# The high part of the projections' weights made by ScalarE instead of VectorE, with the weights' parts and the late batches' parts at other steps

**Profile.** The page is one execution under the profiler, slowest core; times in us unless marked ns, Lnnn a source line. Parts: engine busy times, 40 slices in busy tenths (PEclk is TensorE's granted clock), DMA queues, the critical chain, the costliest instruction groups (busy, mean ns, idle before and its releaser), DMA issues. The chain is left out here.

```text
span 3276.6 us, 80722 instructions
## 1 busy us (share of the span) xinstructions
PE 3079.7 (94%) x29936; PEld 2732.0 (83%) x29936; DVE 2650.9 (81%) x5117; ACT 2531.3 (77%) x7059; POOL 2082.8 (64%) x1536
## 2 busy tenths in 40 slices
PE   5898886689999999999999999999999999999997
PEld 4666663479998999989999989999899998999996
DVE  3379888988789888788888898878988878888884
ACT  2787884478787888888888878888788887888784
POOL 5347644766666666666666676667676767666661
PEclk7889896799999999999999999999999999999998
DMA  3111100110001000001100011000100000100000
GB/s 128 58 35 59 48 4 23 33 32 8 2 2 37 26 22 2 2 21 33 31 2 2 11 34 39 2 2 2 37 26 22 2 2 21 33 30 8 8 5 27
DMA packets 27780, 75.04 MB, mean 23 GB/s; under 512 B 4120, under 2 KB 9848, under 8 KB 27256
## 3 DMA queue, kind: packets, MB, share of 16 engines
q1 hardware_dynamic: 22224, 52.63, 5.1%
q0 software_dynamic: 4864, 16.78, 1.6%
q10 hardware_dynamic: 304, 0.47, 0.1%
HBM read 65.68 MB, written 4.19 MB: 21 GB/s over the span
## 5 line engine op out<-in xcount | busy, mean ns | idle before, releaser
L1596 POOL TENSOR_TENSOR turned<-by_cos,turned 128x512 f32<-128x512 f32 x384 | 494.8, 1289 | 823.0 <-DVE turned L2129 822.8
L1600 POOL TENSOR_TENSOR rnorm<-norm,half 128x8 f32<-128x8 f32 x384 | 786.6, 2048 | 0.0
L1903 ACT ACTIVATE prob<-ps_s,ebias,rnorm 128x128 f32<-128x128 f32 x1536 | 681.0, 456 | 64.9 <-DVE ebias L2150 64.2
L2143 DVE TENSOR_REDUCE negmax<-ps_s 128x8 f32<-128x1024 f32 x192 | 234.9, 1224 | 284.0 <-PE ps_s L1710 283.9
L1912 ACT ACTIVATE prob_t<-ps_t 128x512 f32<-128x512 f32 x384 | 229.7, 598 | 224.2 <-PE ps_t L1719 219.4
L2158 DVE TENSOR_TENSOR prob<-prob,rinv 128x512 f32<-128x512 f32 x384 | 376.8, 981 | 13.1
L1654 PE MATMUL ps_qk<-w_hi,x_hi 128*128 128x512 f32 x768 | 336.4, 438 | 34.0 <-DVE turned L2129 27.4
L1799 PE MATMUL ps_f<-hid_hi,w_hi 128*128 128x256 f32 (+1 forms) x1056 | 309.0, 293 | 5.6 <-DVE hid_lo L2204 5.6
L1903 ACT ACTIVATION_READ_ACCUMULATOR prob<-ps_s,ebias,rnorm 128x1 f32 x1536 | 312.3, 203 | 0.0
L1654 PE MATMUL ps_qk<-w_lo,x_hi 128*128 128x512 f32 x768 | 305.5, 398 | 0.0
L1654 PE MATMUL ps_qk<-w_hi,x_lo 128*128 128x512 f32 x768 | 305.1, 397 | 0.0
(11 more groups left out here) (289 smaller groups left out, 9780.9 us busy)
## 6 DMA issues: line engine op xcount, KB each, us to landing
w_raw<-in_w_qkv SPq DMA_DIRECT2D x24, 768.0 KB, 4.8
w_raw<-in_w SPq DMA_DIRECT2D x12, 693.0 KB, 4.1
w_raw<-in_w_o SPq DMA_DIRECT2D x12, 512.0 KB, 3.5
w_raw<-in_w SPq DMA_DIRECT2D x6, 768.0 KB, 4.4
x_tok<-in_x SPq DMA_DIRECT2D x8, 256.0 KB, 2.7
kept<-x_t SPq DMA_DIRECT2D x8, 256.0 KB, 2.0
w_raw<-kept SPq DMA_DIRECT2D x8, 256.0 KB, 3.1
out<-rows_out SPq DMA_DIRECT2D x8, 256.0 KB, 2.9
```

The lines of the kernel that those rows point to most:

```text
L1596: G.tensor_tensor(turned[:, k, :], by_cos[:, :], turned[:, k, :], ALU.add).then_inc(s["turned"], 1)
L1600: G.tensor_tensor(rnorm[:, i % RR, :], norm2[:, k, :], half[:, :], ALU.pow).then_inc(s["rnorm"], 1)
L1903: last = A.activation(prob[:, k, h, :], half_bank(h % 2, k)[:, T(h // 2)], ACT.Exp, bias=ebias[:, i // NU % 2, k, h:h + 1], scale=rnorm[:, ...
L2143: V.tensor_reduce(negmax[:, k, :, :].rearrange("p u (c o) -> p o u c", o=2), ps_s[:, :, :].rearrange("p o (u c k) -> p o u c k", u=NU, c=2 ...
```

**Starting point.**

- time, median of 3 runs: 3277.29 us (3274.79 to 3278.84)
- the profiled execution's own time / its span: 3278.03 us / 3276.6 us
- granted TensorE clock, mean: 0.965 of full speed
- busy: TensorE matmul: 3079.7 us, 94%
- busy: VectorE: 2650.9 us, 81%
- busy: ScalarE: 2531.3 us, 77%
- busy: GpSimd: 2082.8 us, 64%

**Task.**

```python
x = x + attn(cond(x, ...), ...)          # the front
x = x + ffn(cond2(x, cond_512, ...), ...)   # cond2: end of the front; ffn: the six layers

def cond2(x, s, ...):
    kx = modulated_linear(x, s, ...).reshape(B, N, 16, 16)
    A = softmax(einsum('bnhd,bnjd->bnhj', kx, kx) / 4)          # among the heads of a token
    return modulated_linear(einsum('bnhj,bnjd->bnhd', A, kx).reshape(B, N, F), s, ...)

for i in range(6):                       # DEPTH
    # attn_layer: 16 heads of 64, windows of 64 tokens that look one window back
    q, k, v = split(shift_tokens(x) @ Wqkv[i], 3)
    q, k = l2norm(q) * q_scale[i], l2norm(k) * k_scale[i]
    q, k = rotary(q), rotary(k)
    x = local_attention(q, k, v) @ Wo[i] + x
    # ffn_layer
    xn = layer_norm(shift_tokens(x), ln_g[i], ln_b[i])
    a, gate = split(xn @ W1[i] + b1[i], 2)
    x = a * gelu(gate) @ W2[i] + b2[i] + x
```

**Patch.** The copy that makes the high part of a `w_qkv` group moves from VectorE (in `split_wqkv`, one after the other with the subtraction) to ScalarE (`w_qkv_high`, a new part); VectorE keeps the subtraction. The steps of the weights' parts and of the late batches' parts on VectorE, ScalarE, GpSimd and TensorE change, and their places within a step. The parts that recur every unit, group and pass keep their steps and their order among each other on each engine.

| part of the weights (step in the layer) | before | after |
|---|---|---|
| `w_qkv` group 0: high / low | VectorE -2 / VectorE -2 | ScalarE -5 / VectorE -3 |
| `w_qkv` group 1: high / low | 1 / 1 | 1 / 1 |
| `w_qkv` group 2: high / low | 4 / 4 | 3 / 3 |
| `w_qkv` group 3: high / low | 5 / 5 | 4 / 5 |
| `w_o` piece 0: high / low | 9 / 9 | 9 / 11 |
| `w_o` piece 1: high / low | 10 / 12 | 13 / 13 |
| `w_1` piece 0: high / low | 16 / 17 | 15 / 17 |
| `w_1` piece 1: high / low | 18 / 19 | 18 / 18 |
| `w_2`: high / low | 20 / 22 | 20 / 21 |

(Group 0 of layer 0 is split ahead of the steps, as before.)

```diff
+        def w_qkv_high(layer, g):
+            A.wait_ge(s["dma_raw"], 16 * (RAW * layer + g + 1))
+            if layer:
+                A.wait_ge(s["v"], B * UNITS * layer - UNITS + 2 * g + 2)
+            A.activation(w_hi[:, :, g, :].bitcast(F32R), w_raw.ap(), ACT.Copy).then_inc(s["w_hi"], 1)
...
+        w_qkv_high(0, 0)
         A.wait_ge(s["lset"], 6)
         for t in range(STEPS):
...
+            for i in units(t, 4):
+                soften(i)
+            for layer in layers(t, 18):
+                w1_high(layer, 1)
+            for layer in layers(t, 1):
+                w_qkv_high(layer, 1)
...
+            for layer in layers(t, 3):
+                w_qkv_high(layer, 2)
...
+            for layer in layers(t, -5, 1):
+                w_qkv_high(layer, 0)
             for c in lates(t, 3, 3):
                 heads_out(c)
             for i in units(t, 0):
                 project(i)
             for i in units(t, 5):
                 flip_prob(i)
...
+            for layer in layers(t, 4):
+                w_qkv_high(layer, 3)
...
         def split_wqkv(layer, g):                    # VectorE
-            V.wait_ge(s["dma_raw"], 16 * (RAW * layer + g + 1))
-            if layer:
-                V.wait_ge(s["v"], B * UNITS * layer - UNITS + 2 * g + 2)
-            V.tensor_copy(w_hi[:, :, g, :].bitcast(F32R), w_raw.ap()).then_inc(s["w_hi"], 1)
             V.wait_ge(s["w_hi"], NG * layer + g + 1)
             V.tensor_tensor(w_lo[:, :, g, :].bitcast(F32R), w_raw.ap(), w_hi[:, :, g, :], ALU.subtract
                             ).then_inc(s["w_lo"], 1)
```

More of the change, by code:

```diff
@@ L1606, in pool @@
         for t in range(STEPS):
-            for c in lates(t, 14):
-                head_out(c, 1, 2)
+            for c in lates(t, 1):
+                turn_k(c)
+            for c in lates(t, 8):
+                head_out(c, 0, 3)
+            for c in lates(t, 1, 2):
+                head_out(c, 1, 0)
             for i in units(t, 3):
                 rotated(i)
[L1611 to L1616, removed]
+            for c in lates(t, 7):
+                head_out(c, 0, 2)
+            for c in lates(t, 0, 2):
+                head_out(c, 0, 2)
+            for c in lates(t, 3, 2):
+                head_out(c, 1, 1)
             for c in lates(t, 6):
                 head_out(c, 0, 1)
[L1619 to L1632, removed]
             for c in lates(t, 5):
                 head_out(c, 0, 0)
-            for c in lates(t, 2, 2):
+            for c in lates(t, 0, 2):
+                head_out(c, 0, 3)
+            for c in lates(t, 11):
+                head_out(c, 1, 0)
+            for c in lates(t, 3, 2):
                 head_out(c, 1, 2)
@@ L1638, in pool @@
                 hidden_lo(q, 0)
+            for c in lates(t, 12):
+                head_out(c, 1, 2)
+            for c in lates(t, 4, 2):
+                head_out(c, 1, 3)
+            for c in lates(t, 14):
+                head_out(c, 1, 3)
+            for c in lates(t, 11):
+                head_out(c, 1, 1)
             for q in passes(t, 20):
@@ L1642, in pool @@
                 hidden_lo(q, 1)
-            for c in lates(t, 11):
-                head_out(c, 1, 1)
     def pe():
@@ L1821, in pe @@
                 w_2_mm(q, 0)
[L1822 to L1827, removed]
             for q in passes(t, 20):
                 hidden_mm(q, 1)
[L1830 to L1833, removed]
             for q in passes(t, 27):
@@ L1837, in pe @@
                 flip_qk(i)
+            for c in lates(t, 14):
+                heads_out(c)
+            for c in lates(t, 0, 3):
+                flip_heads(c)
             for q in passes(t, 19):
                 rstd_row_mm(q)
+            for c in lates(t, 2, 3):
+                heads_out(c)
             for q in passes(t, 18):
@@ L1849, in pe @@
                 score(r)
+            for c in lates(t, 8, 2):
+                heads_out(c)
             for i in units(t, 5):
@@ L1853, in pe @@
                 mean_mm(q)
-            for c in lates(t, 13):
-                flip_heads(c)
             for q in passes(t, 14):
@@ L1861, in pe @@
                 hidden_mm(q, 3)
+            for c in lates(t, 4, 2):
+                flip_heads(c)
             for q in passes(t, 21):
                 hidden_mm(q, 4)
+            for c in lates(t, 13):
+                flip_heads(c)
             for q in passes(t, 20):
@@ L1982, in hidden_hi @@
             A.activation(hid_hi[:, cut, :].bitcast(F32R), gate[:, cut, :], ACT.Copy).then_inc(s["hid_hi"], 1)
+        w_qkv_high(0, 0)
         A.wait_ge(s["lset"], 6)
         for t in range(STEPS):
-            for c in lates(t, 14):
-                flip_heads(c)
+            for i in units(t, 4):
[4 more added lines that the diff above has]
+                w_qkv_high(layer, 1)
+            for c in lates(t, 2, 3):
+                flip_heads(c)
+            for c in lates(t, 2):
+                head_mirror(c, 0)
+            for q in passes(t, 20):
+                hidden_read(q, 0)
+            for c in lates(t, 3):
+                head_exp(c, 0)
+            for i in units(t, 2):
+                flip_qk(i)
+            for c in lates(t, 7):
+                head_mirror(c, 1)
+            for q in passes(t, 23):
+                hidden_hi(q, 0)
+            for layer in layers(t, 3):
+                w_qkv_high(layer, 2)
+            for q in passes(t, 19):
+                linear_hi(q)
             for c in lates(t, 15):
                 heads_out(c)
[L1990 to L2005, removed]
+            for layer in layers(t, 13):
+                w_o_high(layer, 1)
+            for r in groups(t, 8):
+                attend(r)
             for c in lates(t, 7):
                 head_exp(c, 1)
-            for r in groups(t, 8):
-                attend(r)
             for q in passes(t, 21):
@@ L2013, in act @@
                 hidden_read(q, 2)
-            for c in lates(t, 1, 3):
+            for c in lates(t, 7, 2):
                 flip_heads(c)
-            for layer in layers(t, 9):
-                w_o_high(layer, 0)
+            for layer in layers(t, 15):
+                w1_high(layer, 0)
             for q in passes(t, 22):
                 gelu(q, 0)
-            for c in lates(t, 2):
-                head_exp(c, 0)
             for q in passes(t, 25):
                 hidden_hi(q, 1)
+            for layer in layers(t, -5, 1):
+                w_qkv_high(layer, 0)
+            for c in lates(t, 3, 3):
+                heads_out(c)
             for i in units(t, 0):
@@ L2041, in act @@
                 w2_high(layer)
+            for layer in layers(t, 9):
+                w_o_high(layer, 0)
             for q in passes(t, 22):
                 gelu(q, 1)
+            for c in lates(t, 9, 2):
+                heads_out(c)
+            for c in lates(t, 13):
+                flip_heads(c)
     def dve():
@@ L2247, in dve @@
         for t in range(STEPS):
+            for c in lates(t, 0, 2):
+                head_out(c, 0, 0)
+            for c in lates(t, 5):
+                head_out(c, 0, 0)
+            for q in passes(t, 0):
+                take_x(q)
+            for q in passes(t, 23):
+                hidden_read(q, 5)
+            for c in lates(t, 6):
+                head_out(c, 0, 1)
+            for c in lates(t, 3):
+                head_prod(c, 1, 0)
+            for c in lates(t, 5):
+                head_prod(c, 1, 2)
@@ new lines, in dve @@
+            for r in groups(t, 4):
+                soften(r)
+            for i in units(t, 1):
+                rotate(i)
+            for c in lates(t, 7):
+                head_scores(c, 1, 3)
+            for layer in layers(t, 21):
+                w2_low(layer)
+            for c in lates(t, 2, 2):
+                head_out(c, 1, 0)
+            for q in passes(t, 16):
+                add_x(q)
+            for c in lates(t, 2):
+                head_prod(c, 0, 3)
+            for c in lates(t, 9):
+                head_out(c, 0, 3)
@@ L2248, in dve @@
+            for c in lates(t, 8):
+                head_weights(c, 1)
+            for c in lates(t, 2):
+                head_scores(c, 0, 2)
+            for c in lates(t, 4, 2):
+                head_out(c, 1, 3)
             for c in lates(t, 3):
                 head_prod(c, 1, 1)
[L2250 to L2263, removed]
+            for c in lates(t, 3):
+                head_weights(c, 0)
+            for layer in layers(t, 0):
+                tables(layer)
             for c in lates(t, 0):
                 head_prod(c, 0, 0)
+            for i in units(t, 5):
+                weigh(i)
@@ new lines, in dve @@
+            for layer in layers(t, 5):
+                split_wqkv(layer, 3)
+            for q in passes(t, 25):
+                gate_value(q, 1)
+            for c in lates(t, 13):
+                head_out(c, 1, 3)
+            for c in lates(t, 11):
+                head_out(c, 1, 1)
+            for c in lates(t, 1, 2):
```

(85 more changed lines are left out.)

**Effect.** About level: a run takes 0.36% less time than it did.

| | before | after |
|---|---|---|
| time, median of 11 runs each | 3276.74 us | 3265.95 us |
| ratio, after to before | | 0.9964, 95% interval 0.9951 to 0.9977 |
| span of the profiled execution | 3276.6 us | 3269.9 us |
| busy TensorE / VectorE / ScalarE / GpSimd, us | 3079.7 / 2650.9 / 2531.3 / 2082.8 | 3082.9 / 2620.5 / 2562.4 / 2058.0 |

The kernel became 0.36% faster, 11 to 12 us. VectorE lost 30 us of busy time, ScalarE gained 31 us.

The account below looks back on a forecast made before the run. TensorE was taken to set the pace in the layers, with VectorE busiest at the handover, where TensorE starves. Handover 7 us plus five later starts 2 us made 9 us: 3277.3 becomes 3268 us, range 3257 to 3277.

Parts of the forecast that it names:

- the side foretold: Whole kernel: faster than before, given a chance of 0.64, against 0.27 for within 0.2% and 0.09 for slower.
- one term was 2.2 us too large: Handover from the front to the layers: 7 us gained.
- another 5.9 us too small: Five later layer starts: 0.4 us gained at each, 2 us together.
- 0.4 us each: Five later layer starts: TensorE's idle time is small, 1.56 us in a 50 us stretch, so 2 us gained together.
- mostly hidden: In the layers: TensorE sets the pace, busy 48.44 of 50 us against VectorE's 46.01, so VectorE's copies mostly cost nothing.
- 5 us from fewer late parts: Handover: fewer of VectorE's late-batch parts between x_lo and first rotation give back about 5 us of a 13.3 us wait.
- 1 us of them given back: Handover: the late batches' pieces, spread over later steps, take perhaps 1 of the 5 us again.
- 3 us from layer 0's copies: Handover: layer 0's four copies are 4 to 5 us with the long ones; three of them count 3 us.
- The first copy of layer 0 gains nothing: Layer 0: its first copy still precedes the low part, now on the slower engine, so 0 us gained.
- ScalarE's price: ScalarE's copies of 1536 columns: an estimated 1.5 us each, 36 us in all for 24, against 954 ns on VectorE.
- The way to the other side: Six layer starts: ScalarE delays softmax about 2 us each, GpSimd's late parts eat the handover gain; 3286 us, thought unlikely.
- over 10 us of room in 50: In the layers: ScalarE is busy 37.54 us of a 50 us stretch, so its delaying the softmax was thought unlikely.

**Why the prediction was right, and where its terms were not.**

The forecast was 3268 us, the kernel took 3265.95 us, on the side foretold. Its sum was 9 us and the measured gain 11 to 12 us; but the sum was put together from terms of the wrong size, and that it came near is partly luck: one term was 2.2 us too large and another 5.9 us too small. The stage times below are read from traces lined up at VectorE's first instruction behind the barrier that ends the front.

**The main cause.** The copies of 954 ns that make the high parts of the `w_qkv` groups, four in a layer, left VectorE's queue at the five later layer starts, and ScalarE makes them early enough that VectorE does not stand for them. From 8 units ahead of a layer to 24 units into it the kernel before takes 218.3 to 218.8 us and the changed one 216.7 to 217.3 us, 7.9 us over the five. With VectorE making the copy again at the new steps none of this was left (+0.5 us over the five, ratio 0.9993); with the copies alone moved, and each layer's first one at step -5, 5.9 us of it were there (ratio 0.9964). The handover from the front gave 4.8 us more.

**At the later starts the prediction counted 0.4 us each; it was 1.6 us.** This is the step that failed. It took VectorE's copies as mostly hidden because TensorE was busy 48.44 of 50 us in such a stretch, against 46.01 of VectorE. But VectorE goes without a gap for several units there, in the order of its queue, so a copy of 0.95 us delays the rotation and GpSimd behind it. In the kernel before:

```profile
1465.47 0.95 DVE L2071 CAST w_hi<-w_raw 128x1536 fp32r<-128x1536 f32 x1
...
1468.13 0.68 DVE L2180 TENSOR_TENSOR hidden<-x,ps_f 128x512 f32<-128x512 f32 x1
```

TensorE's wait for `hid_lo`, a low part that GpSimd makes, fell from 1.3 to 0.4 us. The 1.56 us that TensorE was idle in the 50 us row became 0.43 us, so most of what the prediction had in hand and discounted to a quarter was won. But the row was no bound: from 8 units ahead of layer 2 to 24 units into it the time fell by 1.76 us and TensorE's idle time by 1.13 us (2.44 to 1.31), and over the five starts by 7.9 and 5.8 us (12.55 to 6.75). The matmuls there are the same 2256 at each start and as long in sum within 0.1%, so the rest lies in how closely they follow each other, and not in rows that the trace shows as idle.

**At the handover it counted 7 us; it was 4.8 us.** It counted 5 us from fewer late parts between the first x_lo and the first rotation, 1 us of them given back, and 3 us from layer 0's copies. The first was seen as foretold: TensorE's longest wait for the rotation fell from 13.3 to 6.9 us, and unit 1 came 8.3 us earlier. But more was given back than 1 us, as the parts moved out of the way stand in the next steps. With the late parts' order alone in place, unit 1 came 8.4 us earlier than before and unit 11 came 1.8 us later. In the changed kernel the lead was 5.6 us at unit 4, 1.9 us at unit 10, and 4.8 us once the first units were over. With the late parts back at their old places 2.2 us stayed, so their order was worth 2.6 us in the traces; the timed median did not get worse without it (3265.4 us). The copies were worth little there: with them back on VectorE 4.0 of the 4.8 us stayed, a difference of 0.8 us which is within what the same code varied by (up to 1.0 us). The terms do not add up singly: the late parts' order alone gave 1.6 us, and the copies alone 2.6 us in one kernel and 1.6 us in another that is the same up to there. So no exact split of the 4.8 us is claimed, and what the later steps of the weights' parts gave stays open.

**The first copy of layer 0 gains nothing: right.** In the changed kernel VectorE sat idle 1.24 us for it, about as long as its own copy had taken (1.17 us):

```profile
571.99 1.76 DVE L2084 TENSOR_TENSOR w_lo<-w_raw,w_hi 128x1536 fp32r<-128x1536 f32 x1 [1.24 <-ACT w_hi L1939]
```

**ScalarE's price: right.** 1.5 us a copy was estimated and 1.484 us measured. The Trainium skill, "Perfetto Trace Analysis", section "Optimizing Scalar/DVE Operations", has the same trade: where VectorE has a performance mode for an operation it is the faster one, but when it is saturated it may make sense to give some work to ScalarE. The traces agree, 954 against 1484 ns, and 0.36% less time.

**The way to the other side** was that ScalarE, held in its order, would delay the softmax by about 2 us a start; it was called unlikely because ScalarE has over 10 us of room in 50. It did not happen. Its price was added up loosely (2 us at six starts are 12 us, which is 3289 us and not 3286), and its reason for being unlikely looked at the wrong engine. With the first group's copy at step -3 instead of -5, one line, the changed kernel's starts were 1.5 us longer each and the gain there was gone. There VectorE, whose subtraction came next, stood idle 3.33 us for the copy; it had its reduction and `ebias` ready 1.5 us later than otherwise, and ScalarE itself was then idle 1.80 us, waiting for them. So ScalarE had room for the copy even there, and the delay went through the engine that needed its result. ScalarE was busy 19.1 of the 21.4 us around it (with two gelu parts and their table loads) and 10.0 of 13.6 us in the two units ahead, which bears on how fast a delay is made good; no run kept the copy at step -3 with a later subtraction, so that VectorE's wait makes the 1.5 us is read from the trace and not shown by a run. In the changed kernel the copy at step -5 is made 9.9 us before VectorE's subtraction starts. It runs without an idle ScalarE ahead of it too, but the next idle time takes it up:

```profile
1425.54 1.47 ACT L1939 ACTIVATE w_hi<-w_raw 128x1536 fp32r<-128x1536 f32 x1
1426.91 0.58 ACT L1876 ACTIVATE sq<-ps_qk 128x512 f32<-128x512 f32 x1
...
1428.46 0.60 ACT L1912 ACTIVATE prob_t<-ps_t 128x512 f32<-128x512 f32 x1 [0.44 <-PE ps_t L1719]
1429.45 0.46 ACT L1903 ACTIVATE prob<-ps_s,ebias,rnorm 128x128 f32<-128x128 f32 x1 [0.39 <-DVE ebias L2161]
```

What else stays open: the last 1.1 us between the last unit and the end. That stretch took from 83.3 to 87.7 us over the eight traces, with the same code, so it is not put down to the change. Nor is it known why layer 4 takes 0.3 us more between its start and the next in every kernel where ScalarE makes the copies.

**What to carry to other kernels.**

When a piece of work goes to another engine, look at who needs its result next: the same copy on ScalarE cost 1.5 us a layer when VectorE's subtraction came right behind it, and nothing two steps earlier, though ScalarE was busy 78 to 79% of the span in both. Where an engine runs without gaps in a fixed order, taking work out of its queue can pay even though another engine shows 97% busy. It pays less than what is taken out (3.8 us of copies a layer gave 1.6 us at a start), and the idle time that a row shows for the busiest engine is a first size for it and not a bound (1.56 us in the row, up to 1.8 us gained). And when a change of 0.3% is to be understood, line the traces up at a barrier and at a recurring instruction: the front, the same code in all, ended between 552.9 and 571.8 us in the eight traces, more than the whole effect, while most stretches of the same code in the layers repeated within 0.1 us.

**What the runs showed of the hardware.**

Some of VectorE's instructions at the handover take far longer beside a GpSimd instruction than elsewhere. In the kernel before, the first cast to x_hi (VectorE) and the GpSimd instruction beside it:

```profile
568.99 2.55 DVE L2111 CAST x_hi<-state 128x514 fp32r<-128x514 f32 x1
...
568.12 3.14 POOL L343 TENSOR_TENSOR prodo<-sc,kd 128x1024 f32<-128x1024 f32 x1 [2.85 <-DVE o L1289]
```

TensorE's wait of 6.6 us for the first x_lo ends behind this cast. The same cast takes 418 ns in the median of 48; this one ends at 571.54 us, 0.3 us after GpSimd's ends at 571.26. In the changed kernel the cast took 0.42 us, and the subtraction behind it fell beside a GpSimd instruction instead:

```profile
575.25 2.70 DVE L2124 TENSOR_TENSOR x_lo<-state,x_hi 128x514 fp32r<-128x514 f32 x1
...
575.05 2.34 POOL L343 TENSOR_TENSOR prodo<-sc,kd 128x1024 f32<-128x1024 f32 x1 [3.78 <-DVE o L1289]
```

2.70 us against a median of 0.695 us. The Trainium skill, "SBUF — State Buffer", section "Who interferes with whom", says that VectorE shares one pair of ports with GpSimd: a VectorE instruction in a two-port mode, which a cast can enter, and a GpSimd instruction hold it as an exclusive lock, so that the later of the two waits for the whole of the other; and a VectorE instruction with two inputs in SBUF, as this subtraction is, contends with a GpSimd one that reads SBUF. By that rule both were held. The trace agrees: they took 2.1 and 2.0 us more than their medians, and both end within 0.6 us of the GpSimd one that had begun before them. No run here took GpSimd's late parts away, so how much of the handover this costs was not measured.
